# Expert slots filled by an on-chip index and gathers, in place of scatters

## What was changed

The normalized rows are written twice, in token order, to `xn_dram` (row j·T + t is token t for its j-th expert), and `y_dram` takes the same order. From the positions VectorE makes, for each of the 18 pairs of tile and choice, a one-hot of the row within a slot (`pick`) and a one-hot of the slot, multiplied by the row number and by the gate (`what`). TensorE multiplies them and sums the 18 products in PSUM: the result is each slot row's index and gate. GpSimd then gathers each slot's rows by that index, which also serves the scatter of its results. The slot memory, its zeroing, the 18 scatters, the slot loads and the tails are gone.

```diff
@@ load_y
-            q.dma_start(yb[0:n, i, :], y_dram[2 * P * i:2 * (P * i + n), :].rearrange("(p k) c -> p (k c)", k=2)).then_inc(ld_y[i], 16)
+            rows = y_dram.rearrange("(k t) c -> t k c", k=2)[P * i:P * i + n]
+            q.dma_start(yb[0:n, i, :].rearrange("p (k c) -> p k c", k=2), rows).then_inc(ld_y[i], 16)
@@ SyncE
-            sp_.wait_ge(slot_out, 2 * TF * 16)
-            for s in range(2):
-                sp_.dma_start(sl_x[:, s, :], slot_dram[s * P:(s + 1) * P, 0:C]).then_inc(sl_ld[s], 16)
-            sp_.dma_start(tail[:, :, :], slot_dram[:, C:ROW].rearrange("(s p) c -> p s c", p=P)).then_inc(ld_tail, 16)
...
+            for i0, i1 in ((0, EARLY), (EARLY, TF - 1)):
+                sp_.wait_ge(n2, i1)
+                for j in range(2):
+                    rows = xn_dram[j * T + i0 * P:j * T + i1 * P, :].rearrange("(i p) c -> p i c", p=P)
+                    sp_.dma_start(rows, xn2[:, i0:i1, :]).then_inc(xn_out, 16)
...
@@ GpSimd
-            pool.dma_start(slot_dram.rearrange("(s p) c -> p s c", p=P),
-                           empty[:, :].unsqueeze(1).broadcast_to([P, SLOTS, ROW])).then_inc(slot_zero, 16)
...
-            pool.wait_ge(slot_zero, 16)
-            pool.wait_ge(rt_pos, 1)
-            for i in range(TF):
-                n = rows_of(i)
-                for j in range(2):
-                    pool.indirect_dma_start(
-                        out=slot_dram, out_offset=bass.IndirectOffsetOnAxis(ap=posu[0:n, j, i:i + 1], axis=0),
-                        in_=xn2[0:n, i, :], in_offset=None).then_inc(slot_out, 16)
-
-
-            pool.wait_ge(sl_g, 2)
+            def gather(s):
+                if s >= 2:
+                    pool.wait_ge(sl_tx, s - 1)
+                pool.indirect_dma_start(
+                    out=sl_x[:, s % 2, :], out_offset=None, in_=xn_dram,
+                    in_offset=bass.IndirectOffsetOnAxis(ap=idx[:, s:s + 1], axis=0),
+                    bounds_check=2 * T - 1, oob_is_err=False).then_inc(sl_ld[s % 2], 16)
+
+            pool.wait_ge(xn_out, 16 * 6)
+            pool.wait_ge(rt_idx, 1)
+            for s in range(4):
+                gather(s)
             for s in range(SLOTS):
+                if s + 4 < SLOTS:
+                    gather(s + 4)
                 pool.wait_ge(sl_yr, s + 1)
@@ VectorE
-            dve.tensor_copy(posu[:, :, :], posf[:, :, :]).then_inc(rt_pos, 1)
             shared_h(KS + 7)
 
+            dve.wait_ge(k_late, LATE)
+            at_pos = posf[:, :, :].rearrange("p j t -> p (j t)")
...
+            then(dve.tensor_tensor(reach[:, :, :], each(at_pos, SLOTS + 1),
+                                   slot_at[:, :].unsqueeze(1).broadcast_to([P, 2 * TF, SLOTS + 1]), ALU.is_ge))
+            then(dve.tensor_reduce(slot1[:, :], reach[:, :, :], AX_X, ALU.add))
+            then(dve.scalar_tensor_tensor(out=row_of[:, :], in0=slot1[:, :], scalar=-float(P), in1=at_pos, op0=ALU.mult, op1=ALU.add))
+            shared_h(KS + 8)
+            then(dve.tensor_tensor(inside[:, :, :], reach[:, :, 0:SLOTS], reach[:, :, 1:SLOTS + 1], ALU.subtract))
+            dve.tensor_tensor(what[:, :, 0, :], inside[:, :, :], each(row_y[:, :, :].rearrange("p j t -> p (j t)"), SLOTS),
+                              ALU.mult).then_inc(rt_pick, 1)
+            dve.tensor_tensor(what[:, :, 1, :], inside[:, :, :], each(odds[:, :, :].rearrange("p j t -> p (j t)"), SLOTS),
+                              ALU.mult).then_inc(rt_pick, 1)
+
+            def pick_rows(k):
+
+                if k >= PICKS:
+                    dve.wait_ge(rt_sum, k - PICKS + 1)
+                dve.tensor_scalar(pick[:, k % PICKS, :], row_no[:, :], row_of[:, k:k + 1], None, ALU.is_equal).then_inc(rt_pick, 1)
+
+            for k in range(PICKS):
+                pick_rows(k)
+            shared_h(KS + 9)
+            for k in range(PICKS, 9):
+                pick_rows(k)
+            shared_h(KS + 10)
+            for k in range(9, 14):
+                pick_rows(k)
+            assert KS + 12 == len(UPS)
+            shared_h(KS + 11)
+            for k in range(14, 2 * TF):
+                pick_rows(k)
             then(dve.tensor_tensor(cmps[:, :, :], upto[:, :].unsqueeze(1).broadcast_to([P, SLOTS, E]),
...
+            dve.wait_ge(rt_sum, 2 * TF)
+            then(dve.tensor_scalar(fetched[:, :], ps[:, 4, SUMS:SUMS + SLOTS], NOBODY, None, ALU.add))
+            dve.tensor_copy(idx[:, :], fetched[:, :]).then_inc(rt_idx, 1)
+            dve.tensor_copy(gate[:, :], ps[:, 4, SUMS + SLOTS:SUMS + 2 * SLOTS]).then_inc(rt_gate, 1)
...
@@ TensorE
+            def select(k):
+
+                pe.wait_ge(rt_pick, 2 + k + 1)
+                n = rows_of(k % TF)
+                pe.matmul(ps[:, 4, SUMS:SUMS + 2 * SLOTS], pick[0:n, k % PICKS, :],
+                          what[0:n, k, :, :].rearrange("p v s -> p (v s)"),
+                          start=(k == 0), stop=(k == 2 * TF - 1), skip_group_check=True).then_inc(rt_sum, 1)
+
             for v in range(KS + 5, len(UPS)):
                 shared_up(v)
+                if v >= KS + 9:
+                    for k in range(*((0, 5), (5, 10), (10, 2 * TF))[v - KS - 9]):
+                        select(k)
+
...
+                    if i == DOWN.index(4):
+                        pe.wait_ge(rt_gate, 1)
```

More of the change, by code:

```diff
@@ L42 @@
 SLOTS = (2 * T + E * (P - 1)) // P
-ROW = C + 4
+PICKS = 4
 NOBODY = 4096.0
@@ L59, in fused_layer @@
     mix_dram = nc.dram_tensor("mix_dram", [B, HEADS * N * HD], F32, kind="Internal").ap()
-    slot_dram = nc.dram_tensor("slot_dram", [SLOTS * P, ROW], F32, kind="Internal").ap()
+    xn_dram = nc.dram_tensor("xn_dram", [2 * T, C], F32, kind="Internal").ap()
     y_dram = nc.dram_tensor("y_dram", [2 * T, C], F32, kind="Internal").ap()
@@ L130, in fused_layer @@
         assert over[0] >= a0 + E * KH * C * 4
-        xn2 = place("xn2", [P, TF, ROW], where=over)
+        xn2 = place("xn2", [P, TF, C], where=over)
         m1 = place("m1", [P, TF], where=over)
@@ L205, in fused_layer @@
         sl_x = place("sl_x", [P, 2, C])
+        pick = nc.alloc_sbuf_tensor_at("pick", [P, PICKS, P], F32, offset=at[0])
         xsT = place("xsT", [P, 2, C])
@@ L210, in fused_layer @@
         before = place("before", [P, P])
+        at_blocks = at[0]
         blocks = place("blocks", [P, KC, P])
@@ L214, in fused_layer @@
         pb = place("pb", [P, C])
+        after = [at_blocks, at[0]]
+        reach = place("reach", [P, 2 * TF, SLOTS + 1], where=after)
+        inside = place("inside", [P, 2 * TF, SLOTS], where=after)
         cb = place("cb", [P, 3, KC])
         eps = place("eps", [P, 1])
-        empty = place("empty", [P, ROW])
         st = place("st", [P, TA, 6])
@@ L225, in fused_layer @@
         slot_no = place("slot_no", [P, SLOTS])
[L226 to L230, removed]
+        row_y = place("row_y", [P, 2, TF])
+        row_no = place("row_no", [P, P])
+        slot_at = place("slot_at", [P, SLOTS + 1])
+        fetched = place("fetched", [P, SLOTS])
+        odds = place("odds", [P, 2, TF])
+        slot1 = place("slot1", [P, 2 * TF])
+        row_of = place("row_of", [P, 2 * TF])
+        what = place("what", [P, 2 * TF, 2, SLOTS])
         gate = place("gate", [P, SLOTS])
@@ L236, in fused_layer @@
         posf = place("posf", [P, 2, TF])
-        posu = place("posu", [P, 2, TF], U32)
         upto = place("upto", [P, E])
@@ L250, in fused_layer @@
         ld_hb = sem("ld_hb")
-        ld_tail = sem("ld_tail")
-        h_out, slot_zero = sem("h_out"), sem("slot_zero")
+        h_out = sem("h_out")
         mix_out = [sem(f"mix_out{b}") for b in range(B)]
-        slot_out, o_r, o_out = sem("slot_out"), sem("o_r"), sem("o_out")
+        xn_out, o_r, o_out = sem("xn_out"), sem("o_r"), sem("o_out")
         sl_ld = [sem(f"sl_ld{i}") for i in range(2)]
@@ L257, in fused_layer @@
         ld_y = [sem(f"ld_y{i}") for i in range(TF)]
-        k_set, k_ready, k_empty, w3_z = sem("k_set"), sem("k_ready"), sem("k_empty"), sem("w3_z")
+        k_set, k_ready, k_late, w3_z = sem("k_set"), sem("k_ready"), sem("k_late"), sem("w3_z")
+        rt_pick, rt_sum, rt_gate, rt_idx = sem("rt_pick"), sem("rt_sum"), sem("rt_gate"), sem("rt_idx")
         wp_t, wp_c, x_t, x_c, x_ca = sem("wp_t"), sem("wp_c"), sem("x_t"), sem("x_c"), sem("x_ca")
@@ L277, in fused_layer @@
                              "n2_t", "n2_c", "n2_l", "r_l", "lg_r", "lg_z"))
-        rt, rt_both, rt_pre, rt_dif, rt_pos, rt_ex, rt_done = (
-            sem(n) for n in ("rt", "rt_both", "rt_pre", "rt_dif", "rt_pos", "rt_ex", "rt_done"))
+        rt, rt_both, rt_pre, rt_dif, rt_ex, rt_done = (
+            sem(n) for n in ("rt", "rt_both", "rt_pre", "rt_dif", "rt_ex", "rt_done"))
         we_h, we_l, we_p, ws_h, ws_l, ws_z, lg_t = (
@@ L283, in fused_layer @@
         s_up, s_sil, s_h, s_dn, s_o = (sem(n) for n in ("s_up", "s_sil", "s_h", "s_dn", "s_o"))
-        sl_tx, sl_xh, sl_xl, sl_a, sl_b, sl_si, sl_hr, sl_th, sl_hh, sl_hl, sl_yp, sl_yr, sl_d, sl_g, y_a = (
```

(55 more changed lines are left out.)

## The program it belongs to

```python
def _L0_ffn_ref(x, Wg, W1, W2, W3, Ws1, Ws2, Ws3):
    E, K = 8, 2
    ...
    xf = x.reshape(-1, c)
    router = xf @ Wg
    top_logits, idx = jax.lax.top_k(router, K)
    probs = jax.nn.softmax(top_logits.astype(jnp.float32), axis=-1).astype(x.dtype)
    w = jnp.zeros((n, E), x.dtype).at[jnp.arange(n)[:, None], idx].add(probs)
    h = jax.nn.silu(jnp.einsum('tc,ech->eth', xf, W1)) * jnp.einsum('tc,ech->eth', xf, W2)
    y = jnp.einsum('eth,ehc,te->tc', h, W3, w)
    hs = jax.nn.silu(xf @ Ws1) * (xf @ Ws2)
    y = y + (hs @ Ws3).reshape(b, t, c)
    return y
...
h = h + _L0_ffn_ref(_layernorm(h, axis=-1), ...)
```

## Where the time went without the edit

| | |
|---|---|
| median of 3 runs | 328.11 us (327.42 to 329.26) |
| profiled execution, own time | 327.57 us |
| its span | 325.8 us |
| TensorE busy | 281.1 us, 86% |
| VectorE busy | 170.9 us, 52% |
| ScalarE busy | 133.9 us, 41% |
| GpSimd busy | 82.6 us, 25% |
| chain that ended last: TensorE, DMA, GpSimd, VectorE | 64%, 14%, 6%, 6% |

### One profiled run, no edit

The page is one execution under the profiler, slowest core; times in us unless marked ns, Lnnn a source line. Parts: engine busy times, 40 slices in busy tenths (PEclk is TensorE's granted clock), DMA queues, the critical chain, the costliest instruction groups (busy, mean ns, idle before and its releaser), DMA issues.

```text
span 325.8 us, 5461 instructions
## 1 busy us (share of the span) xinstructions
PE 281.1 (86%) x1731; PEld 255.1 (78%) x1732; DVE 170.9 (52%) x403; ACT 133.9 (41%) x250; POOL 82.6 (25%) x99
## 2 busy tenths in 40 slices
PE   2269999999889989499979999589999999999950
PEld 2158899998687866389969977379999999999920
DVE  0157766586657663884484379432433343434226
ACT  2023465596451703442743294023443444344300
POOL 9405100036000200000740688401322232223210
PEclk9999999999999987699999999958999999999995
DMA  5983129949232563590000122331222122210048
GB/s 180 215 242 147 38 73 352 394 168 344 51 53 27 156 115 42 145 267 0 0 2 1 70 97 74 82 39 50 76 81 66 54 66 74 75 57 26 2 149 277
DMA packets 46217, 36.09 MB, mean 111 GB/s; under 512 B 24661, under 2 KB 41782, under 8 KB 46183
## 3 DMA queue, kind: packets, MB, share of 16 engines
q1 hardware_dynamic: 41855, 24.45, 27.3%
q0 software_dynamic: 3280, 8.78, 8.1%
q10 hardware_dynamic: 1064, 2.62, 2.6%
HBM read 25.02 MB, written 12.42 MB: 115 GB/s over the span
## 4 chain that ended last, share of the span: by engine, by line
PE 64%; DMA 14%; POOL 6%; DVE 6%; issue 5%; ACT 2%; SPq 1%; ACTq 1%; POOLq 0%; DVEq 0%
PE ps L1514 16%; PE ps L1532 8%; PE ps L1429 8%; POOL slot_dram L549 6%; PE ps L1274 6%; PE ps L1284 5%; DMA xst<-in_x_dram 5%; DMA mix_dram<-ogt 4%; PE ps L1240 4%; PE ps L1522 3%; DMA xs<-mix_dram 2%; PE ps L1364 2%; PE ps L1479 2%; DVE hb L1170 2%; PE ps L1334 1%
## 5 line engine op out<-in xcount | busy, mean ns | idle before, releaser
L557 POOL DMA_INDIRECT y_dram<-sl_y,idx x25 | 24.6, 986 | 79.0 <-ACT sl_y L755 79.0
L1514 PE MATMUL ps<-w12h,sl_xTh 128*128 x100 | 35.8, 358 | 0.2 <-issue 0.2
L1144 DVE TENSOR_TENSOR sl_hTl<-ps,sl_hTh 128x384 fp32r<-128x384 f32 x25 | 13.9, 558 | 37.8 <-ACT sl_hTh L749 37.8
L1514 PE MATMUL ps<-w12l,sl_xTh 128*128 x100 | 33.6, 336 | 0.0
L1514 PE MATMUL ps<-w12h,sl_xTl 128*128 x100 | 33.5, 335 | 0.0
L755 ACT ACTIVATE sl_y<-ps,gate 128x256 f32<-128x256 f32 x25 | 11.9, 475 | 42.4 <-PE ps L1532 42.4
L549 POOL DMA_INDIRECT slot_dram<-xn,posu x18 | 22.2, 1233 | 19.5 <-issue 19.5
L1498 PE MATMUL ps<-ws,hsT 128*128 128x256 f32 (+3 forms) x108 | 26.9, 394 | 0.0
L1429 PE MATMUL ps<-x2Th,ws12h 128*128 128x384 f32 (+1 forms) x72 | 24.7, 344 | 2.2 <-DVE hsT L1015 2.2
L1498 PEld LDWEIGHTS ps<-ws,hsT 128*128 128x128 f32 (+3 forms) x108 | 18.7, 186 | 7.3 <-issue 5.3
L1429 PE MATMUL ps<-x2Th,ws12l 128*128 128x384 f32 (+1 forms) x72 | 24.1, 335 | 0.0
(11 more groups left out here) (232 smaller groups left out, 721.6 us busy)
## 6 DMA issues: line engine op xcount, KB each, us to landing
w<-in_L_ffn_W_dram SPq DMA_DIRECT2D x16, 352.0 KB, 7.7
slot_dram<-empty POOLq DMA_DIRECT2D x1, 3250.0 KB, 12.9
sl_x<-slot_dram SPq DMA_DIRECT2D x25, 128.0 KB, 2.0
w<-in_L_ffn_W_dram SPq DMA_DIRECT2D x8, 256.0 KB, 4.4
ws<-in_L_ffn_Ws_dram SPq DMA_DIRECT2D x2, 704.0 KB, 5.2
hb<-h_dram SPq DMA_DIRECT2D x1, 1024.0 KB
xs<-mix_dram SPq DMA_DIRECT2D x8, 128.0 KB, 2.0
yb<-y_dram SPq DMA_DIRECT2D x4, 256.0 KB, 5.1
```

What stands on the lines that cost most here:

```text
L557: pool.indirect_dma_start(out=y_dram, out_offset=bass.IndirectOffsetOnAxis(ap=idx[:, s:s + 1], axis=0), in_=sl_y[:, s % 2, :], in_offset=N ...
L1144: dve.tensor_tensor(sl_hTl[:, j, :], ps[:, 4 * j + 2, 0:KH * P], sl_hTh[:, j, :], ALU.subtract).then_inc(sl_hl, 1)
L1514: ins = pe.matmul(ps[:, 4 * j + n, 0:H], x[:, j, k * P:(k + 1) * P], w[:, at12], start=(k == 0 and w is w12hf and x is sl_xTh), stop=(k == ...
```

## Forecast, written ahead of the run

The stage from routing to the first slots was taken to decide: 7.5 us of selecting against earlier rows and full clock, first down-product at 222.0 us instead of 222.5 us. Gain almost entirely spent: 327.6 us, range 324.0 to 331.3 us.

## Measured

The edit cost 0.65% of the run time.

The changed kernel took 331.51 us (median of 20 runs, 328.32 to 333.35), the kernel before 328.88 us in runs beside it (326.78 to 330.31). The ratio is 1.0065, with a 95% interval of 1.0044 to 1.0086: slower by 0.65%, about 2.1 us, where 0.5 us less was forecast. The medians lie 2.6 us apart, and the median is 0.2 us above the range. The profiled execution took 331.81 us and has a span of 329.7 us. It lies 4.2 us above the profiled execution of the kernel before, so the two traces show more than the typical loss.

What follows compares the result with a forecast made beforehand.

Steps and rivals of the forecast that it cites:

- the list of what is removed: Between routing and the first expert product: scatters and reload go, so rows lie ready before the shared products end.
- The cost of the selecting: Ahead of the shared down-products: 18 selecting products, some 4 us, and waits on VectorE's arrays and picks; 7.5 us in all.
- The three pauses between up-products: TensorE stalls of about 3.3, 1.7 and 2.7 us after the last three up-products, selecting included, summed as 7.5 us.
- What the early rows give back: At the first slot: start about 1.4 us after the shared products, full clock, first down-product about 5.3 us later.
- the slots keep their period: In the slots after the first down-product: the time per slot stays as it was.
- The rival that was named: At the shared products: selecting gaps drop the clock, some 8 us at half speed add 4 us, 332 us; slower overall 0.25.
- pieces of 1 KB: At the end, in the combining loads: loading in pieces of 1 KB may give 0.3 us back.

## Review

### Why the prediction was wrong

The forecast was next to no change, 327.6 us, in a range of 324.0 to 331.3 us, from a sum over the stage between the routing and the first slots. The kernel took 331.51 us, 0.65% more than the kernel before.

- **The step that failed is the list of what is removed.** It named the scatters and the reload as work, and took everything ahead of the routing to stay where it was, a cost of nothing. The zeroing of the slot memory was gone too, and with it GpSimd's wait for the first expert weights, behind which stood nine additions of a bias to the rows of `hb`. They started at 54.7 us and not at 71.9 us, across VectorE's splits of q1 and k1 into high and low parts, whose subtractions and casts took 0.97 and 0.89 us and not 0.55 and 0.36 us. TensorE paused 0.60 us for the last split, the granted clock fell to 0.5, that is to 1.2 GHz, for some 3 us near 78 us and again near 92 us, and the routing began 2.87 us later. Of these, 0.20 us were there at the splits already.
- **The main cause is that collision.** With only the wait put back, the changed kernel took 328.85 us, 1.0015 times the kernel before (0.9979 to 1.0051), and its routing began at 164.39 us and not at 166.44 us. With the additions held just until the splits are done, the ratio was 1.0018 (0.9982 to 1.0054), on a chip where the changed kernel measured again stood at 1.0052 (1.0019 to 1.0085). On that chip the executions with the collision are 1.57 us longer on average than those without it, uncertain by about 1.0 us. What is left without the collision, 0.1 to 0.2%, is inside the uncertainty: the change to the slots by itself is worth nothing that can be measured.
- **The cost of the selecting was right.** Ahead of the shared down-products TensorE computes 18 products that make the index, and waits for VectorE's one-hots (picks). Forecast were 7.5 us for both. The traces show 7.21 us: from the beginning of the routing to the shared down-products it takes 30.61 us after and 23.40 us before. The three pauses between up-products were put at 3.3, 1.7 and 2.7 us, which add to 7.7 us and not to 7.5 us; they took 2.8, 1.7 and 2.4 us.
- **What the early rows give back was right.** Forecast was a first slot about 1.4 us behind the shared products, at the full clock, with 5.3 us to its first down-product. It came 1.58 us behind them (217.79 to 219.37 us), and took 5.58 us. Over the stage the change gained 0.41 us, and the same 0.4 us shows in the traces of three variants of the changed kernel, which moved GpSimd's additions or the order of the rows (a fourth, with a slow up-product in the routing, took 1.4 us longer). So the expected gain went where the prediction put it: into the selecting.
- **That the slots keep their period was 0.4 us off.** From the first slot's down-product to the last it takes 87.3 us in all six traces of the changed kernel and its variants, and 86.9 us in both traces of the kernel with scatters. That is as much as the stage ahead of them gained.
- **The rival that was named did not come.** It had the clock fall in the gaps between the selecting products, for 332 us. That the time is near this is a coincidence: the clock was 1.00 from 183 to 218 us, and fell a hundred microseconds earlier.
- **The kernel before did not pay for the same collision.** With its additions moved early, its routing began 3.06 us later, yet it took 0.9982 times the time (0.9943 to 1.0021). It waited for scattered rows ahead of the slots, and its first slots then ran at a low clock; in the one trace with the early additions the wait was 0.85 us shorter and the clock low for less time behind it, and the first down-product came at 222.18 us, where it had been at 222.49 us. The change took that wait away, so that a delay ahead of the routing now reaches the slots whole: the first down-product of a slot followed the routing's beginning by 58.51 us where that came at 166.44 us, and by 58.51 us where, with late additions, it came at 164.39 us.
- **The end was given 0.3 us for pieces of 1 KB, without ground.** The forecast of 327.6 us, which is 0.5 us under the three runs of the kernel before, leaves them out. From the last slot's product to the end it took 16.4 to 17.5 us in eight executions, and 1 KB and 2 KB pieces stand at both sides of that (16.5 us with either, in two of them).
- **A part of the miss is the base.** The three runs that the forecast started from have a median of 328.11 us, the twenty beside the changed kernel one of 328.88 us. These 0.8 us are more than the 0.2 us by which the time lies above the range.

The Trainium skill's page "SBUF — State Buffer" (section "Who interferes with whom") says that a VectorE instruction in a two-port mode, which a cast can enter, and one with two inputs in SBUF contend with a GpSimd instruction that reads SBUF, and that the later one blocks. The traces agree: the cast went from 0.36 to 0.89 us and the subtraction from 0.55 to 0.97 us while the additions ran, and both are back when the additions run elsewhere. In which mode the cast ran no trace shows.

Left open is the link from the pause to the clock. Four traces have a pause of TensorE near 63 us: with 0.57, 0.60 and 0.89 us the clock fell near 78 us, with 0.46 us it did not. The four traces without a pause have no fall there. One trace with a pause and one without have a fall near 106 us, and less time at the low clock later. The beginning of the routing goes with the time at the low clock between 70 and 163 us: 10.2 to 13.7 us where it began at 163.4 to 164.4 us, 17.1 us where it began at 165.73 us, and 20.5 us where it began at 166.44 and 166.63 us. All executions together, profiled or not, point the same way. Their mean granted clock was 0.949 to 0.957 in 20 of the 32 executions of the changed kernel, and in one of the 34 of its three variants without the collision. Four of the 32 had 0.966 or more and took 328.3 to 328.6 us; the other 28 took 329.4 to 333.4 us. A run that was to make the pause without GpSimd, by two more products on VectorE, ended its last split at 62.60 us and made no pause. So the fall is shown to go with the collision in most executions, and what decides it in one execution is not.

### What to carry to other kernels

When an instruction with a wait is taken out, look at what stood behind that wait on the same engine: it will now run earlier, and the question is against what. Here a wait for weights had, without meaning to, kept GpSimd clear of VectorE. And a stage that waits for its slowest input can hide delays ahead of it; when that wait is removed, what was free before the stage may have to be paid.

### What the runs showed of the hardware

TensorE's clock fell while the engine was busy. In the changed kernel TensorE had no idle time between 74 and 85 us, and the granted clock was 0.5 from about 78.3 to 81.7 us, in the midst of products that ran at 1.00 in the kernel before. The only idle time on TensorE between 42 and 78 us, where the kernel before has none, was the pause of 0.60 us, some 15 us earlier; behind it the products ran about 1 us later.

VectorE and GpSimd both slowed where they collided: VectorE's cast from 0.36 to 0.89 us and its subtraction from 0.55 to 0.97 us, GpSimd's addition of 128x256 from 0.73 to 0.86 us (means of eight).

One gather of 128 rows of 1 KB holds GpSimd for 1.07 us, a scatter of as many for 1.02 us (means of 25). With both in one slot of 3.5 us, the way from the first slot's down-product to the last took 87.3 us, where it was 86.9 us with the scatter alone.
